# Four neighbouring weight rows to a partition: 8 KB pieces into SBUF, and a copy out of PSUM with a step of four columns

## The chip, the cores and the metric

The kernel runs on all 8 cores of one Trainium2 chip; every core runs the same program on its own 1024 of the 8192 token rows. A time is the device time of one launch in microseconds (us), that of the slowest core. "Median" is the median of several runs of the same kernel.

## What is computed

A cross attention with layer norm in front and a residual, then a feed-forward block with block quantized weights and activations. E is 512, the hidden width 2048, a batch has 2048 rows and 77 keys.

```python
def block_quant(v, m_bits, bk):                 # m_bits 3, bk 32: 32 neighbours of a row share an exponent
    vb = v.reshape(*lead, K // bk, bk)
    amax = jnp.max(jnp.abs(vb), axis=-1, keepdims=True)
    e = jnp.floor(jnp.log2(jnp.maximum(amax, tiny)))
    scale = jnp.exp2(e - m_bits)
    return (jnp.round(vb / scale) * scale).reshape(v.shape)

x = x + attention(layernorm(x), ctx, mask)      # q, k, v, softmax over 77 keys, output projection
h = gelu(block_quant(layernorm(x)) @ block_quant(w_fc).T + b_fc)       # w_fc is 2048 x 512
x = x + block_quant(h) @ block_quant(w_proj).T + b_proj                # w_proj is 512 x 2048
```

## The kernel before

A core's 1024 rows are two groups of four tiles; a tile is 128 rows on the 128 partitions (`xin`, `x1`). The order of the work is written out by hand, engine by engine, as a list of calls; semaphores join the engines, and there is no scheduler.

**SyncE (SP)** issues every DMA, in one queue: the context, quarters 0 and 1 of the first block of w_fc (`load_part`, line 238), WkT, three columns of biases, the first x group and its mask, quarters 2 and 3, WqN, block 1 of w_fc (`load_weights`, line 245), WvT, bo, block 2, WoT, block 3 (this one waits until VectorE has quantized block 0), the second x group, then the four blocks of w_proj, the biases, and later the transposes of the hidden layer (`flip`) and the stores.

**The weights.** Both matrices are taken in four blocks of 1 MB. A block of w_fc is 512 of its 2048 rows of 512 numbers (2 KB): four rows stand side by side in a partition of `w_in`, which is 128 x 2048 f32 with three slots. A row of w_proj has 8 KB, and a block takes 2 KB of each of its 512 rows. The steps of a block, each on the whole 128 x 2048 tile:

1. VectorE takes the maximum of every 32 neighbours: `quant_max` (line 1047), for block 0 of w_fc `part_max` (line 1028) on each quarter.
2. GpSimd makes the rounding constants (`w_scale`, lines 330 and 332).
3. VectorE rounds to the grid by adding and subtracting (`quant_out`, lines 1072 and 1082), in bf16, into `q_val`.
4. TensorE turns the tile in 128 x 128 pieces into `turn_ps` (`turn`, line 725), eight pieces to a half block (the halves are h = 0 and 1).
5. ScalarE copies each half, 128 x 1024 bf16, out of PSUM into `wfcT` or `wpT` (`turn_away`, line 492). `wfcT` is 128 x 4 x 2048: part c of the input dimension, then the unit (the row of w_fc) as the column.

`fc` (line 856) multiplies with `wfcT`: 8 products of 512 columns for each tile and half of the hidden units, 128 in all. ScalarE seeds their bank with the bias (`seed`, line 564) and takes them out through GELU (`gelu`, line 576).

**Attention, group 0.** PE makes the keys from WkT (the `k` jobs, line 774), multiplies them with WqN (job `keys`, line 762, 32 products), takes their mean (`key_mean`), which VectorE adds (`centre_keys`, line 1148); then the scores (line 794), on VectorE `scores_out` (line 1159) and `scores_max`, the exponentials on ScalarE (line 508), the values from WvT and WoT (lines 774 and 782), and the products with the values (line 830). Among them PE turns x (line 758). `normalize` (line 553) writes the layer norm of two tiles to `xn`, in runs of 32 with one element between. PE multiplies a few constants to pass the time between these jobs (`warm`, line 813).

On VectorE the maxima of block 1 stand right ahead of `centre_keys`, those of block 2 ahead of `scores_out(0)`, and those of block 3 behind `scores_live(0)`. On ScalarE the eight copies to `wfcT` stand among the values, the attention of group 0 and, the last, between the exponentials of group 1 and the first GELU.

In the program's words, block u of w_fc is laid out by the line `wfc_g`, from which both `load_part` and `load_weights` take their source:

```python
wfc_g = w_fc.rearrange("(u r p) k -> u p r k", r=WIDE // E, p=P)
wp_g = w_proj.rearrange("(r p) (u k) -> u p r k", p=P, k=E)
```

Of the kernel before, what the change touches and what calls it, by code (L numbers as in the profile page):

```python
# [14 lines left out]
P = 128  # L15
E = 512
# [11 lines left out]
WIDE = HID  # L28
# [78 lines left out]
def xattn_ffn(nc, x, mask, ctxT, WkT, WqN, WvT, WoT, bq, bk, bv, bo, w_fc, b_fc, w_proj, b_proj, out):  # L107
    with ExitStack() as ctx:
        def sb(name, shape, dt):
            return ctx.enter_context(nc.sbuf_tensor(name, shape, dt))  # L110
# [13 lines left out]
        wfcT = sb("wfcT", [P, KC, HID], BF16)  # L124
# [102 lines left out]
        x_g = x.rearrange("(g p t) e -> g p t e", p=P, t=TILES)  # L227
        out_g = out.rearrange("(g p t) e -> g p t e", p=P, t=TILES)
        mask_g = mask.rearrange("(g p t) k -> g p (t k)", p=P, t=TILES)
        wfc_g = w_fc.rearrange("(u r p) k -> u p r k", r=WIDE // E, p=P)  # L230
        wp_g = w_proj.rearrange("(r p) (u k) -> u p r k", p=P, k=E)

        block = ctx.enter_context(nc.Block())
# [211 lines left out]
        def _(act):  # L445
# [20 lines left out]
            def turn_away(kind, n, h):  # L466

                if True:
                    k = UNIT[kind, n, h]
                    act.wait_ge(turned, k + 1)  # L470
                    src = turn_ps[k % 2]
                    if kind == "wfc":
                        r = HALF // E
                        rows = (n * (WIDE // E) + h * r) * P
                        dst = wfcT[:, :, rows:rows + r * P].rearrange("p c (r h) -> p r c h", r=r)
                        src = src[:, :].rearrange("p (r c h) -> p r c h", r=r, c=KC)
                    elif kind == "wp":
                        r = HALF // E
                        dst = wpT[:, n * KC:(n + 1) * KC, h * r * P:(h + 1) * r * P]\
                            .rearrange("p c (r f) -> p r c f", r=r)  # L480
                        src = src[:, :].rearrange("p (r c f) -> p r c f", r=r, c=KC)
                    elif kind == "x":
                        dst = xqT[:, 2 * n:2 * n + 2, :, :].rearrange("p t c r -> p (t c r)")
                        src = src[:, :]
                    elif h == 2:
                        act.wait_ge(proj_done, n - HQT_RING + 1)
                        dst = hqT[:, n % HQT_RING, HC, :]
                        src = src[:, 0:P]
                    else:
                        dst = hqT[:, n % HQT_RING, h * TURNS:(h + 1) * TURNS, :]  # L490
                        src = src[:, :].rearrange("p (c r) -> p c r", r=P)
                    nc.scalar.activation(dst, src, ACT.Copy).then_inc(turned_out, 1)  # L492
# [106 lines left out]
            job_away("key_bias", 0)  # L599
            job_away("v", 0)  # L600
            turn_away("wfc", 0, 0)
            job_away("v", 1)
            job_away("v", 2)
            turn_away("wfc", 0, 1)
            job_away("v", 3)
            exps(0)
            turn_away("wfc", 1, 0)
            attn_seed(0, 0)
            probs_out(0)
# [728 lines left out]
```

## Time and profile before

| | us |
|---|---|
| median of 3 runs | 152.58 |
| lowest, highest run | 151.11, 153.05 |
| the profiled execution | 150.96 |
| its span on the slowest core (core 3) | 149.2 |
| spans of the other cores | 145.7 to 149.1 |

The span goes from the first to the last instruction of a core. Engines are PE (TensorE; PEld is its weight load), DVE (VectorE), ACT (ScalarE), POOL (GpSimd) and SP (SyncE). "L492" is line 492 of the program. In a row such as `x7 | 15.9, 2278 | 2.5 <-DMA w_in<-in_w_fc 2.5` the group has 7 instructions, is busy 15.9 us, one takes 2278 ns on average, the engine stood idle for 2.5 us right before them, and a DMA ended most of that. PE is busy 85% of the span, DVE 75%, ACT 61% and POOL 28%.

### The profile page before, as it was taken

To read this page: it belongs to the slowest core of one execution; us is meant where nothing else is said; L and a number is where in the kernel's file an instruction comes from. 1 tells how busy PE (TensorE), PEld (TensorE's weight loads), DVE (VectorE), ACT (ScalarE), POOL (GpSimd) and SP (SyncE) were. 2 spreads that over 40 slices of the span, in tenths; PEclk is the share of its full clock that TensorE was granted. 3 is DMA by queue.
4 is the path that set the end of the run, shared out by engine and by line. 5 is a ranking of instruction groups with operands and counts; after the bars stand their busy time and mean duration, and the time that the engine had idled before them with its cause. 6 is when DMAs were issued, how large, how long until landed. Compare 5 with 4: busy or idle time off the path is not lost.

```text
span 149.2 us, 2018 instructions; the slowest of 8 cores (145.7 to 149.2 us)
## 1 busy us (share of the span) xinstructions
PE 127.5 (85%) x749; PEld 75.2 (50%) x749; DVE 112.4 (75%) x126; ACT 90.8 (61%) x139; POOL 41.3 (28%) x59
## 2 busy tenths in 40 slices
PE   1997759999986898575879786998999999999990
PEld 0345649999834567332434332563445444445440
DVE  4100893559799999999999999899999979694000
ACT  0004300312746997699999999998995976704621
POOL 7000320201607049005440518500750270200000
PEclk9999985579999999999999999999999999999999
DMA  4999999999968089104400009103443708579403
GB/s 94 209 256 308 326 284 336 223 282 349 331 238 288 30 210 304 48 2 153 133 0 0 0 0 128 26 0 60 91 82 72 149 21 171 107 133 317 126 0 141
DMA packets 22855, 22.49 MB, mean 151 GB/s; under 512 B 16366, under 2 KB 16750, under 8 KB 21950
## 3 DMA queue, kind: packets, MB, share of 16 engines
q1 hardware_dynamic: 22846, 22.37, 56.4%
q8 instruction: 6, 0.10, 0.3%
q14 instruction: 3, 0.02, 0.1%
HBM read 16.37 MB, written 2.10 MB: 124 GB/s over the span
## 4 chain that ended last, share of the span: by engine, by line
PE 47%; ACT 30%; DMA 9%; SPq 4%; DVE 4%; issue 4%
PE attn_ps L896 10%; PE fc_ps L856 9%; DMA x<-in_WqN 9%; PE proj_ps L896 8%; ACT hid L576 5%; ACT fc_ps L564 5%; PE fc_ps L762 5%; ACT wpT L492 4%; PE fc_ps L774 3%; ACT wfcT L492 3%; PE proj_ps L782 2%; PE turn_ps L725 2%; PE attn_ps L794 2%; ACT x L526 2%; ACT xqT L492 2%
## 5 line engine op out<-in xcount | busy, mean ns | idle before, releaser
L856 PE MATMUL fc_ps<-wfcT,xqT 128*128 128x512 bf16 x128 | 30.1, 379 | 3.8 <-ACT wfcT L492 1.9
L856 PEld LDWEIGHTS fc_ps<-wfcT,xqT 128*128 128x128 bf16 x128 | 11.9, 98 | 19.3 <-ACT wfcT L492 2.4
L1072 DVE SCALAR_TENSOR_TENSOR q_raw<-w_in,q_mid 128x2048 bf16<-128x2048 f32 x8 | 18.3, 2285 | 0.2
L576 ACT ACTIVATE hid<-fc_ps 128x1024 f32<-128x1024 f32 x16 | 16.2, 1021 | 2.8 <-PE fc_ps L856 2.8
L1095 DVE SCALAR_TENSOR_TENSOR h_val<-hid,h_val 128x2048 bf16<-128x2048 f32 x7 | 16.0, 2285 | 2.5 <-POOL h_val L345 2.5
L1047 DVE TENSOR_REDUCE q_top<-w_in 128x64 f32<-128x2048 f32 x7 | 15.9, 2278 | 2.5 <-DMA w_in<-in_w_fc 2.5
L564 ACT ACTIVATE fc_ps<-bfc 128x1024 f32<-128x1024 f32 x16 | 16.3, 1027 | 0.2
L896 PE MATMUL proj_ps<-wpT,hqT 128*128 128x512 bf16 x68 | 16.1, 379 | 0.0
L896 PE MATMUL attn_ps<-wpT,hqT 128*128 128x512 bf16 x68 | 15.9, 379 | 0.0
L1088 DVE TENSOR_REDUCE h_top<-hid 128x64 f32<-128x2048 f32 x7 | 15.9, 2279 | 0.0
L813 PE MATMUL attn_ps<-identb 128*128 128x512 bf16 x38 | 11.5, 451 | 4.7 <-DVE identb L1206 3.0
L343 POOL TENSOR_SCALAR h_pow<-h_top 128x64 f32<-128x64 int16 x7 | 9.1, 1295 | 22.7 <-DVE h_top L1088 21.5
L725 PEld LDWEIGHTS turn_ps<-identb,q_val 128*128 128x128 bf16 x160 | 10.3, 100 | 6.9 <-issue 3.7
L725 PE MATMUL turn_ps<-identb,q_val 128*128 128x128 bf16 x160 | 12.0, 222 | 2.0 <-DVE q_val L1082 0.9
L1082 DVE TENSOR_TENSOR q_val<-q_raw,q_mid 128x2048 bf16<-128x2048 bf16 (+1 forms) x12 | 12.6, 1047 | 0.4
L1135 DVE BATCH_NORM_STATS2 bn<-xin 128x6 f32<-128x512 f32 x8 | 5.2, 679 | 9.9 <-DMA xin<-in_x 9.9
L896 PEld LDWEIGHTS attn_ps<-wpT,hqT 128*128 128x128 bf16 x68 | 6.6, 98 | 7.7
L896 PEld LDWEIGHTS proj_ps<-wpT,hqT 128*128 128x128 bf16 x68 | 6.6, 98 | 7.5
L453 ACT ACT_TABLE_LOAD x1 | 1.3, 1283 | 13.2 <-PE fc_ps L774 13.2
L813 PEld LDWEIGHTS attn_ps<-identb 128*128 128x128 bf16 x38 | 4.2, 116 | 9.9 <-issue 3.0
L492 ACT ACTIVATE wfcT<-turn_ps 128x1024 bf16<-128x1024 bf16 x8 | 8.1, 1017 | 0.5 <-PE turn_ps L725 0.5
L762 PE MATMUL fc_ps<-kT,x 128*128 128x77 f32 x32 | 6.9, 411 | 1.7 <-DMA x<-in_WqN 1.7
(102 smaller groups left out, 209.1 us busy)
## 6 DMA issues: line engine op xcount, KB each, us to landing
w_in<-in_w_proj SPq DMA_DIRECT2D x4, 1024.0 KB, 8.8
w_in<-in_w_fc SPq DMA_DIRECT2D x3, 1024.0 KB, 20.1
xin<-in_x SPq DMA_DIRECT2D x2, 1024.0 KB, 16.7
out<-x SPq DMA_DIRECT2D x8, 256.0 KB, 4.3
w_in<-in_w_fc SPq DMA_DIRECT2D x4, 256.0 KB, 7.8
hid<-in_WkT SPq DMA_DIRECT2D x1, 1024.0 KB, 8.4
x<-in_WqN SPq DMA_DIRECT2D x1, 1024.0 KB, 13.7
x<-in_WvT SPq DMA_DIRECT2D x1, 1024.0 KB, 19.7
```

The lines of the kernel that those rows point to most:

```text
L492: nc.scalar.activation(dst, src, ACT.Copy).then_inc(turned_out, 1)
L564: nc.scalar.activation(fc_ps[u][:, :], bfc[:, u * HALF:(u + 1) * HALF], ACT.Copy, scale=1.0 / UNSCALE)\
L576: nc.scalar.activation(hid[T % HID_RING][:, u * HALF:(u + 1) * HALF], fc_ps[u][:, :], ACT.Gelu, scale=UNSCALE).then_inc(staged, 1)
L725: mm = nc.tensor.transpose(turn_ps[k % 2][:, j * P:(j + 1) * P], src[:, col:col + P], identb[:, :])
L762: mm = nc.tensor.matmul(bank[:, m * S2:(m + 1) * S2], wq[:, c, m * P:(m + 1) * P], kT[:, c, :], start=(c == 0), stop=(c == KC - 1))
L813: return nc.tensor.matmul(bank[:, :], identb[:, :], identb[:, :].rearrange("p (o n) -> p o n", o=1).broadcast_to([P, E // P, P]), start=Tr ...
L856: mm = nc.tensor.matmul(fc_ps[u][:, j * E:(j + 1) * E], xqT[:, T, c, :], wfcT[:, c, cols], start=False, stop=(c == KC - 1), skip_group_che ...
L896: mm = nc.tensor.matmul(bank[:, :], hqT[:, T % HQT_RING, c, :], wpT[:, c, :], start=False, stop=(c == HC), skip_group_check=True)
L1047: nc.vector.tensor_reduce(q_top[:, slot, :], w_in[:, w % W_RING, :].rearrange("p (b j) -> p b j", j=BLK), AX.X, ALU.max, apply_absolute_va ...
L1072: nc.vector.scalar_tensor_tensor(out=q_raw[:, 0:blocks * BLK].rearrange("p (b j) -> p b j", j=BLK), in0=src, scalar=SHRINK, in1=mid[:, :, ...
L1088: nc.vector.tensor_reduce(h_top[:, n % 2, :], hid[n % HID_RING].rearrange("p (b j) -> p b j", j=BLK), AX.X, ALU.max, apply_absolute_value= ...
L1095: nc.vector.scalar_tensor_tensor(out=h_val[:, n % H_RING, 0:WIDE].rearrange("p (b j) -> p b j", j=BLK), in0=hid[n % HID_RING].rearrange("p ...
```

## The change

Partition p of a block of w_fc now takes rows 4p to 4p + 3 of the block's 512, where it took rows p, p + 128, p + 256 and p + 384. In DRAM four neighbouring rows are 8 KB in one piece, so the loads of blocks 1, 2 and 3 have one run of 8 KB to a partition in place of four of 2 KB. The quarters of block 0 still take one row of 2 KB to a partition, now 8 KB apart in DRAM.

Quarter r of a turned tile then holds the units 4p + r, p = 0 to 127. ScalarE's copy writes them to the columns n x 512 + 4p + r of `wfcT`: a step of four columns (8 bytes) from one element to the next, where the 128 elements of a run were adjacent. What `wfcT` holds at the end is the same as before.

```diff
-        wfc_g = w_fc.rearrange("(u r p) k -> u p r k", r=WIDE // E, p=P)
+        wfc_g = w_fc.rearrange("(u p r) k -> u p r k", r=WIDE // E, p=P)
...
                     if kind == "wfc":
                         r = HALF // E
-                        rows = (n * (WIDE // E) + h * r) * P
-                        dst = wfcT[:, :, rows:rows + r * P].rearrange("p c (r h) -> p r c h", r=r)
+                        own = wfcT[:, :, n * E:(n + 1) * E].rearrange("p c (h r) -> p r c h", r=WIDE // E)
+                        dst = own[:, h * r:(h + 1) * r, :, :]
                         src = src[:, :].rearrange("p (r c h) -> p r c h", r=r, c=KC)
```

On SyncE the queue keeps its order, and the shapes of three loads change. These are its rows from the third and fourth quarter to the second x group; `x_0` and `x_1` are the buffers that WqN and WvT go to, `in_w_fc` is w_fc:

```order
 L238 DMA w_in<-in_w_fc 128x512 x2
 L273 DMA x_0<-in_WqN 128x2048
-L245 DMA w_in<-in_w_fc 128x4x512
+L245 DMA w_in<-in_w_fc 128x2048
 L275 DMA x_1<-in_WvT 128x2048
 L279 DMA bo_rep<-in_bo 77x512
-L245 DMA w_in<-in_w_fc 128x4x512
+L245 DMA w_in<-in_w_fc 128x2048
 L277 DMA hqT<-in_WoT 128x2048
-L245 DMA w_in<-in_w_fc 128x4x512
+L245 DMA w_in<-in_w_fc 128x2048
 L249 DMA xin<-in_x 128x2048
```

Nothing moved in the queue, and PE, DVE, ACT and POOL run the same instructions in the same order as before.

## Rows read from the trace of the kernel before

**Rows 1.** The page: span, DMA busy in tenths of 40 slices, packets, a group.

```profile
span 149.2 us, 2018 instructions; the slowest of 8 cores (145.7 to 149.2 us)
...
DMA  4999999999968089104400009103443708579403
...
DMA packets 22855, 22.49 MB, mean 151 GB/s; under 512 B 16366, under 2 KB 16750, under 8 KB 21950
...
L1047 DVE TENSOR_REDUCE q_top<-w_in 128x64 f32<-128x2048 f32 x7 | 15.9, 2278 | 2.5 <-DMA w_in<-in_w_fc 2.5
```

**Rows 2.** The chain that ended last, in order of time: start, us, what.

```profile
7.34 13.68 DMA x<-in_WqN
21.06 6.89 PE fc_ps L762 x32
...
40.28 0.91 ACT wfcT L492
...
67.93 0.94 ACT wfcT L492
...
102.01 1.90 PE fc_ps L856 x8
```

**Rows 3.** Windows, core 3: busy (instructions) by engine, granted clock, DMA share, GB/s.

```profile
8.00:12.00 4.00, 3.52 (x17) 1.38 (x15) 0.00 (x0) 0.00 (x0) 0.00 (x0) 1.00 0.93 260
22.50:25.00 2.50, 2.50 (x14) 2.50 (x13) 1.05 (x1) 0.00 (x0) 0.00 (x0) 0.50 0.99 350
45.00:47.50 2.50, 1.96 (x28) 1.67 (x27) 2.50 (x4) 1.64 (x4) 2.13 (x3) 1.00 1.01 310
57.50:60.00 2.50, 1.54 (x14) 1.39 (x13) 2.50 (x4) 1.11 (x2) 2.33 (x4) 1.00 0.93 369
60.00:101.00 41.00, 32.97 (x213) 16.66 (x214) 40.16 (x41) 39.91 (x57) 13.73 (x16) 1.00 0.21 42
```

**Rows 4.** The cores: span and mean granted clock.

```profile
core 1: 145.7 us, clock 0.996
...
core 3: 149.2 us, clock 0.966
```

**Rows 5.** Timeline of PE on core 3: start, us, what, idle before it.

```profile
21.06 6.89 PE L762 MATMUL fc_ps<-kT,x 128*128 128x77 f32 x32 [1.73 <-DMA x<-in_WqN]
```

**Rows 6.** Timeline of PE on core 1, the same products.

```profile
20.78 3.80 PE L762 MATMUL fc_ps<-kT,x 128*128 128x77 f32 x32 [1.28 <-DMA x<-in_WqN]
```

**Rows 7.** Timeline of DVE on core 3.

```profile
26.04 2.29 DVE L1047 TENSOR_REDUCE q_top<-w_in 128x64 f32<-128x2048 f32 x1 [2.49 <-DMA w_in<-in_w_fc]
31.31 0.47 DVE L1148 TENSOR_TENSOR keysT<-keysT,fc_ps 128x308 f32<-128x308 f32 x1 [2.98 <-PE fc_ps L774]
...
35.66 2.28 DVE L1047 TENSOR_REDUCE q_top<-w_in 128x64 f32<-128x2048 f32 x1
```

**Rows 8.** Timeline of SP: the issue of block 2.

```profile
12.16 0.63 SPq L245 DMA_DIRECT2D w_in<-in_w_fc  x1
```

**Rows 9.** DMA issues from 12.1 to 12.8 us: KB, us from issue to landing.

```profile
w_in<-in_w_fc SPq DMA_DIRECT2D x1, 1024.0 KB, 23.3
```

**Rows 10.** ScalarE's groups by form: busy us, mean ns, idle before.

```profile
L492 ACT ACTIVATE wfcT<-turn_ps 128x1024 bf16<-128x1024 bf16 x8 | 8.1, 1017 | 0.5 <-PE turn_ps L725 0.5
...
L553 ACT ACTIVATE xn<-x,shift,rstd 128x512 f32<-128x512 f32 x8 | 6.1, 809 | 2.2 <-DVE shift L1196 2.2
...
L526 ACT ACTIVATE x<-attn_ps 128x512 f32<-128x512 f32 x4 | 2.4, 596 | 0.0
...
L453 ACT ACTIVATE kT<-fc_ps,bk_col 128x77 f32<-128x77 f32 x4 | 1.3, 324 | 1.7 <-PE fc_ps L774 1.6
...
L455 ACT ACTIVATE key_bias<-fc_ps 128x77 f32<-128x77 f32 x1 | 0.2, 238 | 2.0 <-PE fc_ps L774 2.0
```

**Rows 11.** Timeline of ScalarE, what follows the copies of 37.50 and 57.57 us.

```profile
39.07 0.33 ACT L460 ACTIVATE vT<-fc_ps,bv_col 128x77 f32<-128x77 f32 x1 [0.55 <-PE fc_ps L774]
...
60.85 1.52 ACT L553 ACTIVATE xn<-x,shift,rstd 128x512 f32<-128x512 f32 x2 [2.24 <-DVE shift L1196]
```

## The prediction

> **What bounds the kernel now.** I read the page first, then the cores, the chain of waits, ScalarE's groups, and last the DMA views. The profiled execution took 150.96 us, 1.8 us more than the 149.2 us span of its slowest core [rows 1]. That is 1.0% under the median of the runs, 152.58 us; I sum in the profiled execution and then shift to the median.
>
> In the slices of [rows 1] the DMA row stands at 9 through the first third, and the reader could take the start for DMA bound. The chain of waits says otherwise [rows 2]: it goes over a load once, that of WqN, behind which PE starts at 21.06 us. After that it runs over PE, from 40 us mainly over ScalarE, and from 102 us over PE nearly to the end. From 60 to 101 us ScalarE is busy 39.91 of 41.00 us [rows 3], so whatever is added to it there is paid in full.
>
> The second thing to see is the clock. On core 3 the granted clock is 0.50 (the 1.2 GHz level) from 22.5 to 25 us, while the 32 products behind WqN run, and they take 6.89 us [rows 3, 5]. On core 1 they take 3.80 us, its mean clock is 0.996 and its span is 3.5 us shorter [rows 4, 6]. Six of the eight cores have such a mean, from 0.961 to 0.966 (the view has a row for each), so the slowest core is one that had this dip.
>
> **The change part by part.** No engine's order moves; only the shapes of three DMAs change, the addresses of four more, and the output pattern of eight copies on ScalarE. The same bytes are loaded, and wfcT holds the same numbers in the same places, so the 128 products of fc and their weight loads stay as they are.
>
> *The three block loads.* Each goes from 512 runs of 2 KB to 128 runs of 8 KB, so the packets fall by 3 x 384 = 1152, to about 21,700, and those under 8 KB by 1536 [rows 1]. What is that worth in time? Around 45 to 47.5 us the traffic is the 2 KB runs of w_proj's first block: 310 GB/s. For 8 KB runs there are two stretches: 8 to 12 us (WkT and x) at 260 GB/s, and 57.5 to 60 us (the first layer's bias) at 369 GB/s [rows 3]. A block of 1.05 MB takes 3.4 us with small runs by this, and 2.8 to 4.0 us with large ones: it lands up to 0.6 us sooner or 0.6 us later. Nearest is no difference, since in all these stretches the engines' share is 0.93 or more.
>
> *Who waits for them.* VectorE's maxima of the seven whole blocks wait for a load once, 2.5 us, for block 1 at 26.04 us [rows 1, 7]. But behind them VectorE waits again, 3.0 us, for PE's key mean, until 31.31 us [rows 7]. An earlier block 1 only lengthens the second wait, a later one has 3.0 us of room: 0. Block 2 is issued at 12.16 us and lands 23.3 us later, at 35.5 us [rows 8, 9]; its maxima start at 35.66 us, straight behind VectorE's own work [rows 7]. Earlier gives 0. Later has no room: two slow blocks, 1.2 us, would hold up the scores that VectorE has queued behind and with them the exponentials on ScalarE. Block 3 starts without a wait too, and at most all three delays could be paid there. So the ends of this term are 0 and +1.8 us, and I take 0; no gain, because nothing after 21.06 us on the chain waits for a load.
>
> *The four quarter loads of block 0.* Same 256 KB, same 2 KB runs; their source now steps 8 KB. That is the pattern of the w_proj loads with their 310 GB/s; in 22.5 to 25 us, when block 1's closed 2 KB runs came in beside WvT, it is 350 GB/s [rows 3]. All four quarters stand ahead of WqN in SP's queue, so this counts on the chain: 1.05 MB is 3.0 us at 350 and 3.4 us at 310 GB/s. The ends are 0 and +0.4 us, and I take 0, since w_proj's stretch was no slower than that of the 8 KB runs at 260.
>
> *The eight copies.* Each writes 1024 bf16 in wfcT; now every element lies 8 bytes from the last. No row shows a write of ScalarE with such a step. A copy takes 1017 ns now, and a 512-element copy that writes f32 takes 596 ns: (1017 - 596) / 512 = 0.82 ns an element, with twice the bytes in the second at no extra cost that shows [rows 10]. The nearest row for a broken output is xn, 512 elements in 16 runs with a gap between: 809 ns against 596 ns for a plain one. Two operands read from a column explain 2 x (324 - 238) = 172 ns, which leaves 41 ns for 16 breaks, 2.6 ns each [rows 10]. Below nothing it can't go, as the elements are as many. Above, one more slot for each element would be 1024 x 0.82 = 840 ns a copy; the far row, 1024 breaks at 2.6 ns, would be 2.6 us a copy, if single elements broke as runs do. Which copies are paid? The chain goes over six of the eight, the first at 40.28 and the last at 67.93 us [rows 2]. Of the other two, one lies before a wait of ScalarE of 0.55 us and one before a wait of 2.24 us [rows 11]. So the ends are 0 and 6 x 0.84 + 0.3 = +5.3 us, or +16 us by the far row, which I give 0.02. I take 0: the bytes written change nothing in ScalarE's rows, and all the gaps of xn cost 41 ns at most.
>
> The Trainium skill speaks on both sides here, and the sum above needs neither. "SBUF — State Buffer", section "Door 1: The DMA port swizzle", says that two hits in a 16-byte line keep the full rate, so that bf16 may step by up to eight elements: a step of four would be free and the kernel stay at 152.5 us. "Vector Engine (DVE) Microarchitecture Reference", section 5.2, measured on VectorE, says that a port is at full rate only for pairs of adjacent 4-byte words, and that single words cost about 0.65 cycle each: carried over to ScalarE as an estimate, it makes a copy some 0.55 us longer and the kernel about 156 us, which is a case of the first rival below. No run here shows which holds for ScalarE's writes.
>
> *Sum.* 0 (blocks) + 0 (quarters) + 0 (copies) = 150.96 us in the profiled execution, and 152.5 us beside the median of before.
>
> **The rivals.** *The step costs on ScalarE.* At 0.84 us a copy, 152.6 + 5.3 = 157.9 us, 3.5% slower; at half of it 155.1 us, 1.7%. It counts as slower from 0.5 us a copy on. For: ScalarE is the chain there, nothing covers six of the eight, and no row shows the step. Against: the rows on bytes and on gaps. This is the rival on the other side.
>
> *The clock dip goes.* Core 1's products waited 1.3 us for WqN and kept the clock, core 3's waited 1.7 us and lost it [rows 5, 6]. If other landings shortened this gap on all eight cores, the slowest core would win up to 3.5 us: 149.1 us, 2.3% faster. For: the two waits lie only 0.4 us apart. Against: the changed blocks stand behind WqN in the queue, the quarters ahead of it keep their pieces, and every one of the six cores would have to escape.
>
> *The loads get slower.* Both ends at once, 1.8 + 0.4, give 154.8 us, 1.4%. For: 260 GB/s in one stretch of 8 KB runs, and block 2 without room. Against: 369 GB/s in the other.
>
> *The larger pieces pay.* If the queue were the bound, three blocks by 0.6 us would give 1.8 us: 150.8 us. Against it stands the chain.
>
> **How the numbers follow.** A measurement of this kernel can tell about 2% from no change. Forecast (no term counts): 0.72, with its own range of 151 to 153.7 us (the runs of before reach from 151.11 to 153.05 us). ScalarE pays for the step: 0.19, of it 0.16 above 2%. The dip goes: 0.05, all of it faster. Loads slower: 0.03, pieces pay: 0.01, both same. That gives faster 0.05, same 0.79, slower 0.16. The range reaches down to 150.5 us (the fastest run of before less 0.6 us, one block landing sooner), which leaves out the dip's case, and up to 156.3 us, the price of 0.6 us a copy, which leaves out some 0.10 of the first rival.
>
> **What would show it.** Right: the wfcT copies at 1.00 to 1.04 us, packets near 21,700, VectorE's wait before block 1's maxima within 0.6 us of the old 2.5 us and its wait for the key mean longer or shorter by as much, the chain over WqN and then over PE and ScalarE as now. Wrong: copies over 1.1 us, or a mean clock above 0.98 on all cores, or a chain that goes over a load of w_fc.

## The result and the profile after

The changed kernel is slower: 165.36 us median (164.25 to 173.22, 4 runs) against 152.81 us for the kernel before (151.11 to 154.43, 4 runs). The ratio is 1.093, with a 95% interval of 1.085 to 1.102. The forecast was 152.5 us and no change; the time lies outside the range of 150.5 to 156.3 us, beyond the first rival. In some executions of any of these kernels the cores of one die have a lower granted clock and the time is some per cent longer; the ratios and intervals leave such executions out, the medians do not.

The page of the changed kernel, the lines that answer to [rows 1] and the group of the copies [rows 10]:

```profile
span 163.1 us, 2018 instructions; the slowest of 8 cores (155.3 to 163.1 us)
...
PEclk9999985589879655699599999999999999999999
...
DMA packets 21703, 22.49 MB, mean 138 GB/s; under 512 B 16366, under 2 KB 16750, under 8 KB 20414
...
L492 ACT ACTIVATE wfcT<-turn_ps 128x1024 bf16<-128x1024 bf16 x8 | 19.5, 2441 | 3.2 <-PE turn_ps L725 3.2
...
L1047 DVE TENSOR_REDUCE q_top<-w_in 128x64 f32<-128x2048 f32 x7 | 15.9, 2279 | 1.1 <-DMA w_in<-in_w_fc 1.1
```

The packets fell by 1152, as reckoned, and VectorE waits 1.1 us for block 1 in place of 2.5. But a copy to wfcT takes 2441 ns where it took 1017: 1.42 us more, 1.39 ns for each of its 1024 elements, 11.4 us of ScalarE for the eight. The granted clock has, besides the low digits at 25 to 33 us, a longer low stretch from about 53 to 69 us and shorter ones near 45 and 79 us (a digit is 4.1 us).

The chain that ended last, in order of time (start, us, what), beside [rows 2]:

```profile
7.88 14.71 DMA x<-in_WqN
22.63 6.49 PE fc_ps L762 x32
...
39.19 2.36 ACT wfcT L492
...
41.86 2.34 ACT wfcT L492
44.41 5.03 PE proj_ps L782 x8
...
49.92 2.46 ACT wfcT L492
...
54.20 2.34 ACT wfcT L492
...
57.54 2.32 ACT wfcT L492
...
64.17 2.56 PE fc_ps L758 x12
66.73 4.07 PE attn_ps L794 x32
...
73.47 0.08 ACT wfcT L492
73.55 1.99 issue
...
80.43 2.37 ACT wfcT L492
...
115.93 1.90 PE fc_ps L856 x8
```

PE takes over the chain at 115.93 us, where it did at 102.01 us; that is 13.9 us later, and the spans differ by 13.9 us. So all of the loss arises before that point, and what follows is unchanged. The chain goes over seven of the eight copies here; the one at 73.47 us stands as "issue" for most of its time.

Followed step by step, the 13.9 us are these. WqN's products start 1.6 us later (22.63 against 21.06 us). The first two copies together cost 1.3 us (from the start of WqN's products to that of L782 it is 21.8 us, where it was 20.5), less than twice 1.42, as ScalarE had waits of 0.55 and 0.57 us between them before. The other five cost 1.4 us each, 7.1 us in all. What is left, 4.0 us, is PE's own work: 1.4 us in L782, 1.5 us in the last products with the values (L830), and 1.1 us in the turns of x and the scores of group 1 (L758 and L794), which are on the chain now; in the kernel before they were done 0.8 us before VectorE took the scores up. The windows show the clock beside it (columns as in [rows 3]; the granted clock is the third number from the end). First the kernel before, then the changed one, each on its slowest core:

```profile
5.00:40.00 35.00, 31.51 (x203) 26.30 (x201) 18.61 (x26) 7.23 (x16) 6.31 (x9) 0.85 1.00 299
40.00:65.00 25.00, 19.50 (x139) 12.84 (x137) 24.52 (x42) 18.99 (x35) 8.37 (x11) 1.00 0.57 177
65.00:85.00 20.00, 15.80 (x85) 7.38 (x86) 19.86 (x15) 19.87 (x34) 7.01 (x9) 1.00 0.17 53
```

```profile
5.00:40.00 35.00, 29.24 (x189) 24.57 (x187) 17.33 (x20) 6.76 (x14) 5.09 (x7) 0.85 0.96 294
40.00:65.00 25.00, 20.01 (x85) 11.11 (x85) 16.12 (x23) 18.24 (x26) 6.02 (x9) 0.71 0.47 176
65.00:85.00 20.00, 14.19 (x90) 9.67 (x89) 18.79 (x30) 18.46 (x24) 5.28 (x7) 0.85 0.14 54
```

From 40 to 65 us the mean granted clock was 1.00 and is 0.71 now: by the two levels (1.2 and 2.4 GHz), 0.58 of these 25 us, or 14.5 us, at 1.2 GHz. I call such a stretch at the lower level a dip. PE waited 2 us ahead of L782 (for L460, which stands behind a copy) and again ahead of L725, and at the lower level its own work on the chain takes longer. The timeline of PE in the changed kernel shows both (in brackets the idle time and who ended it):

```profile
44.41 5.03 PE L782 MATMUL proj_ps<-hqT,vT 128*77 128x512 f32 x8 [2.02 <-ACT vT L460]
...
52.51 0.61 PE L725 MATMUL turn_ps<-identb,q_val 128*128 128x128 bf16 x8 [1.96 <-ACT wfcT L492]
...
54.65 1.91 PE L830 MATMUL attn_ps<-vals,probsT 77*128 77x512 f32 x2
```

The eight products of L782 take 3.63 us on all eight cores of the kernel before, and 5.0 to 6.7 us on six of the eight here.

### The profile page after: what moved, and what is told of

Its sections match the earlier page's. It is cut to its first block, busy times and chain, and to the rows that moved or that the text cites. A ratio compares the mean times of both kernels' runs of the same rounds, so it can differ in the third digit from the quotient of the medians.

```text
span 163.1 us, 2018 instructions; the slowest of 8 cores (155.3 to 163.1 us)
## 1 busy us (share of the span) xinstructions
PE 135.9 (83%) x749; PEld 79.5 (49%) x749; DVE 113.0 (69%) x126; ACT 102.0 (63%) x139; POOL 42.7 (26%) x59
## 2 busy tenths in 40 slices
DMA packets 21703, 22.49 MB, mean 138 GB/s; under 512 B 16366, under 2 KB 16750, under 8 KB 20414
## 4 chain that ended last, share of the span: by engine, by line
PE 47%; ACT 33%; DMA 9%; SPq 4%; issue 4%; DVE 1%
DMA x<-in_WqN 9%; PE attn_ps L896 9%; ACT wfcT L492 9%; PE fc_ps L856 9%; PE proj_ps L896 7%; ACT hid L576 5%; ACT fc_ps L564 4%; PE attn_ps L794 4%; ACT wpT L492 4%; PE fc_ps L762 4%; PE proj_ps L782 3%; PE fc_ps L758 3%; PE turn_ps L725 2%; PE fc_ps L774 2%; ACT xqT L492 2%
## 5 line engine op out<-in xcount | busy, mean ns | idle before, releaser
L856 PE MATMUL fc_ps<-wfcT,xqT 128*128 128x512 bf16 x128 | 31.6, 393 | 4.1 <-ACT wfcT L492 1.8
L856 PEld LDWEIGHTS fc_ps<-wfcT,xqT 128*128 128x128 bf16 x128 | 12.2, 100 | 21.0 <-issue 3.7
L492 ACT ACTIVATE wfcT<-turn_ps 128x1024 bf16<-128x1024 bf16 x8 | 19.5, 2441 | 3.2 <-PE turn_ps L725 3.2
L725 PE MATMUL turn_ps<-identb,q_val 128*128 128x128 bf16 x160 | 12.8, 231 | 4.3 <-ACT wfcT L492 3.1
L725 PEld LDWEIGHTS turn_ps<-identb,q_val 128*128 128x128 bf16 x160 | 11.1, 105 | 9.9 <-issue 7.1
L813 PE MATMUL attn_ps<-identb 128*128 128x512 bf16 x38 | 10.8, 430 | 4.0 <-DVE identb L1206 3.0
L1183 DVE BATCH_NORM_STATS2 bn<-x 128x6 f32<-128x512 f32 x8 | 5.5, 690 | 6.4 <-ACT x L526 6.4
```

The lines of the kernel that those rows point to most:

```text
L725: mm = nc.tensor.transpose(turn_ps[k % 2][:, j * P:(j + 1) * P], src[:, col:col + P], identb[:, :])
L856: mm = nc.tensor.matmul(fc_ps[u][:, j * E:(j + 1) * E], xqT[:, T, c, :], wfcT[:, c, cols], start=False, stop=(c == KC - 1), skip_group_che ...
```

## The experiments

Theory A was formed from this profile: the step in ScalarE's writes is the whole cause, through the copies' own time and through what PE does and how it is clocked while it waits. Rival B gave a part to the loads, since on the profiled core WqN's products start 1.6 us later (22.63 against 21.06 us).

**The two parts apart.** `e1_loads_only` is the kernel before with the changed line of the loads alone, so that the units come to stand in another order in `wfcT`:

```diff
-        wfc_g = w_fc.rearrange("(u r p) k -> u p r k", r=WIDE // E, p=P)
+        wfc_g = w_fc.rearrange("(u p r) k -> u p r k", r=WIDE // E, p=P)
```

> The changed loads with the copies of before (closed runs of 128), so that the units stand in another order in wfcT; nothing else is left out. Theory A (all of the loss comes from the step in ScalarE's writes and what follows from it): no change against the kernel before, 151 to 154 us, wfcT copies 1.02 us, one clock dip behind WqN on most cores. Rival B (the loads, with WqN landing later in the changed kernel, carry a part): 155 us or more.

152.78 us median (151.83 to 155.88, 10 runs) against 152.11 us (19 runs), ratio 1.007 with an interval of 1.001 to 1.012; copies 1015 ns. The loads alone win nothing, and if anything cost 0.7%, or 1.0 us. `e2_step_only` is the changed kernel with that line as before:

> The loads of before with the copies of the change (a step of four columns), so that the units stand in another order; nothing else is left out. Theory A: as slow as the changed kernel, 163 to 167 us, copies 2.44 us. Rival B: at least 2 us faster than the changed kernel.

163.9 us median (162.24 to 164.40, 4 runs), ratio 1.076 (1.066 to 1.087), copies 2448 ns. The step carries nearly all of the loss. The products of L782 take 3.63 us on all eight cores of e2, so the 1.4 us that they cost in the changed kernel do not come with the step alone; e2's slowest core dips later. Rival B falls as it was stated (e1 at 155 us or more, e2 at least 2 us under the changed kernel), but not wholly: e1's 1.0 us and the 1.5 us between e2 and the changed kernel point to some 1 to 1.5 us for the loads.

The traces show where the loads act, on all cores and not only on the slowest. In the seven kernels here that have the loads of before, SyncE issues WqN between 6.7 and 8.0 us (56 cores, mean 7.2), and its products start at 20.5 us in the mean. In the five with the changed loads it issues WqN between 7.0 and 10.0 us (40 cores, mean 8.4), and the products start at 21.9 us in the mean. From issue to the products' start both take 13.4 to 13.5 us. Ahead of WqN in the queue only the four quarter loads have changed. Against the later start stands that more cores ran WqN's 32 products in 3.8 us, without a dip: 25 of these 40, and 9 of the 48 cores with the old loads and PE's old work ahead of WqN (without `e9_before_kept_busy` below). That the two nearly cancel is read from the traces; no run took them apart.

The cores of these two runs tell more than their slowest ones. First e1, then e2 (span and mean granted clock of core 1):

```profile
core 1: 143.2 us, clock 1.000
```

```profile
core 1: 152.4 us, clock 0.975
```

e1's core 1 had no dip at all. e2's core 1 ran at the upper level up to 40 us and had only short dips later:

```profile
5.00:40.00 35.00, 31.09 (x216) 23.46 (x215) 24.39 (x29) 12.40 (x26) 7.10 (x10) 1.00 0.96 317
40.00:65.00 25.00, 16.70 (x116) 11.70 (x114) 18.71 (x37) 21.70 (x23) 7.56 (x11) 0.93 0.40 143
65.00:85.00 20.00, 15.51 (x88) 7.40 (x89) 17.63 (x12) 19.94 (x31) 7.20 (x7) 0.91 0.16 53
```

Between these two cores lie 9.2 us. Their chains give what the copies cost where PE's clock hardly changes: from the start of WqN's products to PE's last stretch it is 76.2 us in e1 and 85.6 us in e2, of which the seven copies are 8.5 us (8.4 in the changed kernel) and PE's products at the lower level 1.0 us. Between the slowest cores of e2 (162.3 us, clock 0.895) and of the kernel before (149.2 us) lie 13.1 us.

**What about the write costs.** `e3_ladder` adds lone copies behind the last work of an engine, three rounds of each form, each waiting for the one ahead:

```diff
+                    nc.scalar.activation(half[:, 0:1024], src[:, :], ACT.Copy).then_inc(ladder_step, 1)
...
+                    nc.scalar.activation(half[:, 0:4096].rearrange("p (h s) -> p h s", s=4)[:, :, 0], src[:, :], ACT.Copy).then_inc(ladder_step, 1)
...
+                    nc.scalar.activation(half[:, 0:2048].rearrange("p (h s) -> p h s", s=4)[:, :, 0:2],
+                                         src[:, :].rearrange("p (h s) -> p h s", s=2), ACT.Copy).then_inc(ladder_step, 1)
...
+                    nc.scalar.activation(half[:, 0:1024].rearrange("p (s h) -> p s h", s=4), src[:, :].rearrange("p (h s) -> p s h", s=4), ACT.Copy).then_inc(ladder_step, 1)
```

The first of these is L605, closed bf16; L607, L609 and L611 write bf16 at steps of 2, 4 and 8, L613 pairs 8 bytes apart, L619, L621 and L623 write f32 at steps of 1, 2 and 4 elements, and L625 reads PSUM with a step and writes closed.

> The kernel before, and behind its last output on ScalarE (and behind its last tile on VectorE) three rounds of lone copies of 128x1024 into free space, each form on a line of its own. Theory A1 (a lone 2-byte element costs, because less than 4 bytes are written at once): bf16 at steps 2, 4 and 8 all about 2.4 us, pairs of bf16 about 1.0 us, f32 at steps 2 and 4 about 1.0 us. Rival A2 (the distance costs): bf16 at step 2 stays near 1.0 us, step 4 is 2.4 us, step 8 more, and f32 at step 2 (8 bytes) is also about 2.4 us. A step in the read from PSUM: unknown, 1.0 to 2.4 us.

The lines left out of the diff differ in the step, the run or the output type. ScalarE's groups (busy us, mean ns of one):

```profile
L611 ACT ACTIVATE w_in<-turn_ps 128x1024 bf16<-128x1024 bf16 x3 | 14.1, 4692 | 0.1
...
L609 ACT ACTIVATE w_in<-turn_ps 128x1024 bf16<-128x1024 bf16 x3 | 7.3, 2436 | 0.1
L623 ACT ACTIVATE w_in<-turn_ps 128x1024 f32<-128x1024 bf16 x3 | 5.9, 1962 | 0.1
...
L607 ACT ACTIVATE w_in<-turn_ps 128x1024 bf16<-128x1024 bf16 x3 | 3.9, 1309 | 0.1
L621 ACT ACTIVATE w_in<-turn_ps 128x1024 f32<-128x1024 bf16 x3 | 3.2, 1067 | 0.1
...
L613 ACT ACTIVATE w_in<-turn_ps 128x1024 bf16<-128x1024 bf16 x3 | 3.1, 1024 | 0.1
...
L625 ACT ACTIVATE w_in<-turn_ps 128x1024 bf16<-128x1024 bf16 x3 | 3.1, 1024 | 0.1
L605 ACT ACTIVATE w_in<-turn_ps 128x1024 bf16<-128x1024 bf16 x3 | 3.1, 1022 | 0.1
```

Neither A1 nor A2 is right alone. Lone bf16 elements cost more with each doubling of the step: 1022, 1309, 2436 and 4692 ns at steps of 1, 2, 4 and 8. At the same distance of 8 bytes pairs of bf16 (L613) take 1024 ns, f32 elements (L621) 1067 ns and lone bf16 elements 2436 ns. f32 pays clearly only at 16 bytes, 1962 ns. A read of bf16 from PSUM with a step of four elements (L625) costs nothing, 1024 ns. So both the size of what is written at once and its distance count. The changed kernel's 2441 ns are the 2436 ns of the lone copy, so the write pattern alone explains it.

VectorE's groups in the same run (L1344 closed bf16, L1346 step 2, L1348 step 4, L1350 pairs 8 bytes apart, L1355 f32 at step 2):

```profile
L1348 DVE COPY w_in<-q_raw 128x1024 bf16<-128x1024 bf16 x3 | 3.9, 1314 | 0.1
...
L1346 DVE COPY w_in<-q_raw 128x1024 bf16<-128x1024 bf16 x3 | 2.2, 745 | 0.1
L1355 DVE CAST w_in<-q_raw 128x1024 f32<-128x1024 bf16 x3 | 2.1, 695 | 0.1
...
L1350 DVE COPY w_in<-q_raw 128x1024 bf16<-128x1024 bf16 x3 | 1.3, 429 | 0.1
L1344 DVE COPY w_in<-q_raw 128x1024 bf16<-128x1024 bf16 x3 | 1.3, 424 | 0.1
```

It has the same order: pairs cost next to nothing (429 against 424 ns), lone bf16 at a step of four take three times as long. f32 at a step of two takes 695 ns, as closed f32 does (694 ns, L1353).

**The same layout without the step in the write.** `e5_read_steps` keeps the changed loads, and cuts the turned halves by input chunk, so that the step moves to the read:

```diff
+                        if kind == "wfc":
+                            c, r = j // 4, j % 4
+                            col = r * E + (2 * h + c) * P
...
+                        dst = wfcT[:, 2 * h:2 * h + 2, n * E:(n + 1) * E].rearrange("p c (m r) -> p c m r", r=4)
+                        src = src[:, :].rearrange("p (c r m) -> p c m r", c=2, r=4)
```

> The changed loads, result as the reference's: the halves are cut by input chunk, so that ScalarE reads PSUM with a step and writes SBUF in closed order. If only writes with a step cost: copies 1.02 us and 151 to 154 us, as before. If a read from PSUM with a step costs as much: copies about 2.4 us and 163 to 167 us.

Copies 1010 ns, ratio to the kernel before 0.995 (0.988 to 1.003): no change. The median of its 11 runs is 153.96 us (150.98 to 155.66), beside 152.11 us (150.04 to 153.44, 19 runs), so a cost of the loads of about 1% is not excluded by it. `e8_pairs` changes only the order in which a copy goes through its elements:

```diff
-                        own = wfcT[:, :, n * E:(n + 1) * E].rearrange("p c (h r) -> p r c h", r=WIDE // E)
-                        dst = own[:, h * r:(h + 1) * r, :, :]
-                        src = src[:, :].rearrange("p (r c h) -> p r c h", r=r, c=KC)
+                        own = wfcT[:, :, n * E:(n + 1) * E].rearrange("p c (h r) -> p c h r", r=WIDE // E)
+                        dst = own[:, :, :, h * r:(h + 1) * r]
+                        src = src[:, :].rearrange("p (r c h) -> p c h r", r=r, c=KC)
```

> The changed kernel with one copy order changed: ScalarE takes the two rows of a half in turn, so that it reads PSUM with a step and writes pairs of bf16 (4 bytes) 8 bytes apart. Result as the reference's. By the lone copies (pairs 1024 ns, stepped read 1024 ns): copies 1.02 us, 151 to 154 us, no change against the kernel before. If both together cost: copies over 1.3 us and 155 us or more.

The group of its copies, same line and same shape as in the changed kernel:

```profile
L492 ACT ACTIVATE wfcT<-turn_ps 128x1024 bf16<-128x1024 bf16 x8 | 8.1, 1011 | 0.0
```

2441 ns have become 1011 ns by writing two neighbours in a row. The time is 154.52 us median (151.75 to 166.31, 4 runs) against 153.6 us (150.55 to 156.98, 7 runs); there is no interval for it, and one of the four runs took 166.31 us, but in the other three, at 151.75 to 155.35 us, the loss of 12 us is gone.

**Is it ScalarE's time, or the stepped traffic?** `e6_occupied` is the kernel before with two closed copies ahead of each copy to wfcT:

```diff
+                    if kind == "wfc":
...
+                        nc.scalar.activation(spare[:, 0:HALF], turn_ps[k % 2][:, :], ACT.Copy)
+                        nc.scalar.activation(spare[:, HALF:HALF + E], turn_ps[k % 2][:, 0:E], ACT.Copy)
```

> The kernel before, in which each of the eight copies to wfcT has two plain copies ahead of it (1024 and 512 elements, into space that is still free), so that ScalarE is taken for 2.44 us in all, with closed writes. Theory A3 (the loss is the time for which ScalarE is taken, and what waits for it): 162 to 166 us, like the changed kernel. Rival A4 (stepped writes also slow others at SBUF, or the clock): clearly below that, 158 to 161 us.

164.15 us median (163.87 to 173.95, 4 runs), ratio 1.082 (1.048 to 1.117), where e2 has 163.9 us and 1.076. A4, which gave 158 to 161 us, falls: closed writes that hold ScalarE as long (2.4 us from the first extra copy to the end of the third) lose as much, though the interval is wide. Its slowest core has the dips too, granted clock 0.85, 0.74 and 0.76 in the three windows, so stepped writes are not needed for them.

**The dips.** `e7_pe_kept_busy` gives PE products to do where it waited 2 us, in the changed kernel:

```diff
+            for _ in range(8):
+                idle(proj_ps)
             values()
             turn("wfc", 1, 0)
+            pe.wait_ge(sc_ready, TILES)
+            for _ in range(8):
+                idle(attn_ps)
             ready_bank(0, 0)
```

> The changed kernel with 8 idle products of PE ahead of the values and 8 ahead of the priming of attn_ps, both places where PE waits about 2 us for a stepped copy. If the loss beyond the copies' own 8.5 us is the second clock dip (granted clock 0.50 from about 46 to 60 us): the dip goes or shrinks, 159 to 162 us. If the dip is no cost of its own: no change, 163 to 167 us, or slower by the products.

164.93 us median (164.28 to 165.54, 5 runs): no change against the 165.36 us of the changed kernel. The products of L782 take 3.63 us again, on all eight cores, but the dip didn't go. On the slowest core it came later: the last products with the values, the scores of group 1 (4.46 us on the chain) and eight products of fc (L856, 3.57 us) met it there; the window of 40 to 65 us rose to 0.87 and that of 65 to 85 us stood at 0.76:

```profile
40.00:65.00 25.00, 20.82 (x106) 12.45 (x105) 18.18 (x30) 19.77 (x31) 6.92 (x10) 0.87 0.54 182
65.00:85.00 20.00, 13.78 (x80) 8.26 (x80) 16.32 (x20) 18.36 (x23) 4.17 (x6) 0.76 0.15 54
```

`e9_before_kept_busy` tried the same on the kernel before, ahead of WqN:

```diff
-            warm(2)
+            warm(9)
             job("keys", 0)
```

> The kernel before with 7 more idle products of PE ahead of the products with WqN. If the clock dip behind WqN costs 3.5 us as core 1 showed: 148 to 150 us. If WqN's landing sets the time and the dip little: no change.

154.91 us median (154.14 to 155.29, 4 runs) against 153.6 us (7 runs), without an interval: no gain. Yet the dip behind WqN did go: on all eight cores its products take 3.80 us. But on the slowest core other waits took its place (timelines of PE and VectorE):

```profile
20.95 3.80 PE L762 MATMUL fc_ps<-kT,x 128*128 128x77 f32 x32 [1.00 <-DMA x<-in_WqN]
...
38.04 2.37 PE L782 MATMUL proj_ps<-hqT,vT 128*77 128x512 f32 x5 [1.53 <-DMA hqT<-in_WoT]
```

```profile
35.54 2.29 DVE L1047 TENSOR_REDUCE q_top<-w_in 128x64 f32<-128x2048 f32 x1 [3.27 <-DMA w_in<-in_w_fc]
```

PE waits 1.5 us for WoT, VectorE 3.3 us for block 2, and ScalarE 5.7 us behind it for the maxima of the scores. The chain that ended last goes over the load of block 2 here, on seven of the eight cores over a load of w_fc or WoT, where in the kernel before it went over WqN on seven. Then the clock falls after all:

```profile
40.00:65.00 25.00, 20.42 (x99) 13.89 (x98) 19.74 (x36) 13.82 (x28) 8.35 (x11) 0.73 0.52 177
```

So filling one gap moved the dip (e7), and where it took the dip behind WqN away (e9), the loads of block 2 and WoT set the time. The 3.5 us that the prediction gave to a shorter gap before WqN's products were not to be had from that alone.

**Half of the copies.** The loads are those of before and the copies those of the change; in `e10_step_first_four` the step is left out for blocks 2 and 3, as shown against the changed kernel, in `e11_step_last_four` for blocks 0 and 1 (`if n < 2`):

```diff
                         dst = own[:, h * r:(h + 1) * r, :, :]
+                        if n >= 2:
+                            rows = (n * (WIDE // E) + h * r) * P
+                            dst = wfcT[:, :, rows:rows + r * P].rearrange("p c (r h) -> p r c h", r=r)
```

> The loads of before; the copies of blocks 0 and 1 write with a step of four, those of blocks 2 and 3 as before, so that some units stand in another order; nothing is left out. Three of these four copies lie on the chain. Theory A (1.42 us each for those on the chain, clock dips on top): 4.3 us and up to 4 us of dips, 156 to 161 us. If dips cost nothing of their own: 4.3 us, 156.4 us, and half of the loss of all eight in each of the two halves.

> The other half: the copies of blocks 2 and 3 with the step, those of blocks 0 and 1 as before. Three of the four lie on the chain, two of them where ScalarE has no idle time. Theory A: 4.3 us and fewer dips than the first half, as PE waits less there: 156 to 158 us. If the loss of 11 to 12 us needs all eight (a threshold): both halves stay under 156 us.

160.79 us, ratio 1.051 (1.035 to 1.068), and 159.0 us, ratio 1.046 (1.035 to 1.057), both against 152.27 us. By the ratios each half loses 7 to 8 us, of which its copies explain 4.1 and 4.3 us by the prices above. Each half therefore brings some 3 us beyond the copies (at least 1 us by the lower ends of the intervals), the second half more than was expected of it. Their slowest cores had 0.73 in the window of 40 to 65 us, e11's also 0.74 from 65 to 85 us; on e10's the eight products of L782 alone took 6.60 us in place of 3.63. The loss doesn't need all eight copies, and no half is free.

## Why the prediction was wrong

*What bounds the kernel* was right: the chain went over ScalarE, and what was added to it was paid. *The block loads* and *who waits for them*: packets to 21,703, VectorE's wait down from 2.5 to 1.1 us and its wait for the key mean up from 3.0 to 5.1 us, and no gain (e1). Both waits changed by more than the 0.6 us forecast, on another core of another run; the worth of nothing held. *The quarters* were taken as 0, with +0.4 us as the end, from the rate at which their bytes land. What the traces show is another thing, that WqN is issued 1.2 us later behind them and its products start 1.4 us later in the mean. That this cost only about 1 us in e1 (0.7%, interval 0.1 to 1.2%) is luck as far as the prediction goes: more cores kept the clock behind WqN, which no term had.

The step that failed is *the eight copies*: "I take 0: the bytes written change nothing in ScalarE's rows, and all the gaps of xn cost 41 ns at most." The measured term is 1.42 us a copy. Two things were wrong in it. Both rows were of f32 output and runs, and the ladder shows that these are just the forms that are free; they couldn't speak for lone 2-byte elements. And the first upper bound, one more slot for each element or 840 ns, rested on no row: the copies took 1.7 times that, between it and the far row of 2.6 us that was given a chance of 0.02. With the measured price and the rival's own count, six paid copies and a seventh less its wait of 0.55 us, the term is 6 x 1.42 + 0.9 = 9.4 us; the chain pays 8.4 us, since a second wait of 0.57 us also gives way. The sum would have been 161 to 162 us.

The second miss is a term that the sum didn't have. The dip behind WqN stood in the profile, as a thing that might go, and not as a thing that could come again where PE waits. The slowest core lost 13.9 us, of which the seven copies are 8.4 us and 1.6 us lie ahead of WqN's products, on this core of this run; 4.0 us are PE's work. PE's rows on the chain before:

```profile
41.56 3.63 PE proj_ps L782 x8
...
51.93 1.12 PE attn_ps L830 x2
53.07 1.14 PE proj_ps L830 x2
```

After, beside the 5.03 us of L782 shown above:

```profile
60.40 2.07 PE attn_ps L830 x2
62.47 1.71 PE proj_ps L830 x2
```

The same products take 2.9 us longer, at the lower level, and L758 and L794 add 1.1 us. The size is backed from two other sides: 13.1 against 9.2 us between slowest and least dipped cores (e2, e1), and 3 us in each half (e10, e11). No run removed the later dips, so their share is worked out and not shown by itself; what would keep the clock up there stays open.

Of the rivals, *the step costs on ScalarE* was the case that came, beyond its price; *the clock dip goes* came in no run as a gain, though single cores without a dip took 143 to 147 us; in e9 it went behind WqN on all eight cores, and other waits took its place.

The ladder also answers the two rules that were weighed ahead. The Trainium skill, "SBUF — State Buffer", section "Door 1: The DMA port swizzle", lets bf16 step by up to eight elements for free; here ScalarE pays 287 ns already at a step of two and VectorE 745 against 424 ns, so the measurement goes against it. The Trainium skill, "Vector Engine (DVE) Microarchitecture Reference", section 5.2, asks for adjacent pairs, and had the direction. Its 0.65 cycle is for long hops, and it says itself that small non-adjacent steps cost more, which the prediction passed over; 0.55 us a copy was too little against the measured 1.42 us. Its lone 4-byte words, in turn, cost next to nothing at a distance of 8 bytes on both engines (1067 against 1024 ns, 695 against 694 ns).

## What to carry to other kernels

A write of lone 2-byte elements into SBUF is a cost of its own, larger with every doubling of the step; put the step into the read from PSUM, or order the copy so that it writes neighbours in pairs. Where a trace has no row for a form, a lone copy of that form appended to the kernel settles it in one run, and a row with another element size is no stand-in. When a longer step of one engine makes PE wait, the sum needs a term for the clock as well. Fewer packets are worth nothing where no load after the first stretch is on the chain, and a change to the loads at the head of a queue can move when those behind them are issued. When a gap on the chain is closed, look at once for what stands next to it: in e9 it was a load with no room left.

## What the runs showed of the hardware

- ScalarE, 1024 elements into SBUF: lone bf16 at steps of 1, 2, 4, 8: 1022, 1309, 2436, 4692 ns; f32 at 1, 2, 4: 1024, 1067, 1962 ns; bf16 in pairs every 8 bytes 1024 ns. VectorE, lone bf16 at 1, 2, 4: 424, 745, 1314 ns, in pairs every 8 bytes 429 ns (e3).
- A read of bf16 from PSUM by ScalarE in steps cost nothing (1024 ns alone, 1010 ns in e5).
- Three loads of 1 MB in runs of 8 KB in place of 2 KB, with the quarters' source stepping 8 KB, gave a ratio of 1.007 (1.001 to 1.012) (e1). Behind such quarters SyncE issued WqN at 7.0 to 10.0 us (40 cores), behind closed ones at 6.7 to 8.0 us (56 cores).
- Products put into a gap of PE moved the stretch at 1.2 GHz to a later place (e7), or kept the upper level for WqN's products on all eight cores and left six of them at the lower level for a time between 40 and 65 us (e9). What it takes to keep the upper level over the whole kernel stays open.
